# A graph attention layer on one core: the row of target numbers is read from PSUM instead of SBUF

**Profile.** How to read it: one execution, slowest core, us unless ns; L and a number is a source line. 1 busy time by engine, 2 the same in 40 slices (tenths; PEclk the granted TensorE clock), 3 DMA queues, 4 the chain that set the end, 5 groups by cost and what they waited for, 6 DMA issues and landing times.

```text
span 1155.3 us, 16836 instructions
## 1 busy us (share of the span) xinstructions
PE 898.5 (78%) x4885; PEld 726.4 (63%) x4885; DVE 740.9 (64%) x2628; ACT 461.1 (40%) x575; POOL 830.1 (72%) x897
## 2 busy tenths in 40 slices
PE   4613788878878887888888788788788788788786
PEld 3512567667666666666666666666676667666675
DVE  6964567576576576676575576675675666675663
ACT  4645244353253353353253253343443443443410
POOL 1757777777777777777777777777777777777760
PEclk8556779889888988989889889888988989889999
DMA  9576555656655655656556557556556557556540
GB/s 254 188 205 188 150 155 165 188 155 168 185 154 157 194 154 164 191 154 179 177 152 180 172 154 200 155 153 180 172 158 180 170 151 204 151 160 194 151 120 17
DMA packets 174533, 193.43 MB, mean 167 GB/s; under 512 B 124212, under 2 KB 139634, under 8 KB 173873
## 3 DMA queue, kind: packets, MB, share of 16 engines
q0 software_dynamic: 39888, 109.82, 33.9%
q1 hardware_dynamic: 131938, 82.16, 24.9%
q10 hardware_dynamic: 2682, 1.15, 0.5%
HBM read 179.97 MB, written 13.52 MB: 167 GB/s over the span
## 4 chain that ended last, share of the span: by engine, by line
POOL 66%; issue 22%; PE 4%; DVE 1%; DMA 0%; POOLq 0%; ACT 0%; ACTq 0%; DVEq 0%
POOL gathered_rows L852 66%; PE acc L893 3%; DVE wts L1058 1%; DMA gathered_rows<-node_table,index 0%; PE z_ps L926 0%; POOLq L850 0%; PE turn_bank L910 0%; PE aggT_ps L918 0%; DVE ef_a L1038 0%; POOLq L60 0%; ACT agg L994 0%; POOLq L759 0%; ACT ex L1001 0%; ACTq L782 0%; DVE o L1118 0%
## 5 line engine op out<-in xcount | busy, mean ns | idle before, releaser
L852 POOL DMA_INDIRECT gathered_rows<-node_table,index x831 | 798.5, 961 | 261.3 <-issue 252.9
L893 PE MATMUL acc<-gathered_rows,wts 128*128 128x257 f32 x2814 | 752.6, 426 | 120.8 <-DVE wts L1058 108.0
L893 PEld LDWEIGHTS acc<-gathered_rows,wts 128*128 128x128 f32 x2814 | 588.5, 215 | 239.7 <-DVE wts L1058 115.0
L1058 DVE TENSOR_SCALAR wts<-iota,rel,ex 128x128 f32<-128x128 f32 x1407 | 367.6, 364 | 14.0 <-ACT ex L1001 13.4
L979 ACT ACTIVATE apart<-dst_bc,id_now 128x2176 bf16<-128x2176 int16 x147 | 184.1, 1315 | 8.0 <-DMA dst_wide<-dst_pad 7.5
L984 ACT ACTIVATE is_dst<-apart,one_col 128x2176 bf16<-128x2176 bf16 x147 | 184.2, 1316 | 2.5 <-PE d_ps L879 0.5
L1001 ACT ACTIVATE ex<-below 128x17 f32<-128x17 f32 x49 | 10.7, 218 | 385.4 <-DVE below L1106 365.3
L1081 DVE TENSOR_TENSOR r<-gathered_rows,ee 128x17 f32<-128x17 f32 x49 | 9.0, 183 | 240.5 <-DMA gathered_rows<-node_table,index 240.5
L994 ACT ACTIVATE agg<-acc,den 128x256 f32<-128x256 f32 x49 | 23.2, 473 | 187.4 <-DVE den L1068 187.4
L910 PE MATMUL turn_bank<-ident,r 128*17 128x128 f32 x147 | 25.8, 287 | 71.6 <-DVE r L1081 58.0
L910 PEld LDWEIGHTS turn_bank<-ident,r 128*17 128x17 f32 x147 | 11.6, 99 | 88.4 <-DVE r L1081 67.3
(11 more groups left out here) (118 smaller groups left out, 412.7 us busy)
## 6 DMA issues: line engine op xcount, KB each, us to landing
dst_bc<-dst_pad SPq DMA_DIRECT2D x49, 544.0 KB
ef<-in_edge_attr SPq DMA_DIRECT2D x48, 544.0 KB
gathered_rows<-node_table,index POOLq DMA_INDIRECT x831
x_now<-in_x SPq DMA_DIRECT2D x48, 128.0 KB, 5.2
out<-o SPq DMA_DIRECT2D x48, 128.0 KB, 1.9
node_table<-gathered_rows SPq DMA_DIRECT2D x5, 1128.8 KB
x_all<-in_x SPq DMA_DIRECT2D x10, 560.0 KB
dst_wide<-dst_pad SPq DMA_DIRECT2D x49, 17.0 KB
```

Of the source, the lines that this page charges most:

```text
L852: pool.indirect_dma_start(out=rows[:, s, j, :], **on_row(table, index[:, s, j:j + 1])).then_inc(gathered[s], 16)
L893: mm = nc.tensor.matmul(acc[:, w.c % 2, 0:F + 1], wts[:, n, :], rows[0:CH, chunk // G % UNROLL, chunk % G, 0:F + 1], start=(n == first), s ...
L1058: ins = nc.vector.tensor_scalar(wts[:, n, :], iota[:, at:at + WN], rel[:, h, b:b + 1], ex[:, h, b:b + 1], ALU.is_equal, ALU.mult)
```

**Starting point.**

- median of 3 runs: 1155.35 us (1155.11 to 1160.58)
- the profiled execution, its own time: 1157.06 us
- its span in the profile: 1155.3 us
- granted TensorE clock, mean: 0.868 of full speed
- GpSimd (POOL) busy: 830.1 us (72%)
- TensorE (PE) busy: 898.5 us (78%)
- VectorE (DVE) busy: 740.9 us (64%)
- ScalarE (ACT) busy: 461.1 us (40%)
- chain that ended last: POOL 66%, issue 22%, PE 4%, DVE 1%

**Reference program.**

```python
h = jnp.maximum(_layernorm(x, axis=-1), 0.0)
z = h @ W.T
a_src, a_dst, a_e = A[0, :256], A[0, 256:512], A[0, 512:]
logits = z[src] @ a_src + z[dst] @ a_dst + e_feat @ a_e
e = jax.nn.leaky_relu(logits, 0.2)
m = jax.ops.segment_max(e, dst, num_segments=N)
ex = jnp.exp(e - m[dst])
denom = jax.ops.segment_sum(ex, dst, num_segments=N)
h_out = jax.ops.segment_sum((ex / denom[dst])[:, None] * z[src], dst, num_segments=N)
return x + h_out
```

**Patch.** The PSUM tile `ae_ps` becomes a whole bank, `held_ps`, of 512 float32 a partition. Its first 64 hold the attention vector as before, the next 384 a copy of `iota`, made once by VectorE ahead of the loop. The instruction that makes the weights (L1058 before, L1060 after) reads the row of target numbers from this copy. Its two scalars for each partition (the edge's target and its exponential) stay in SBUF, and so does its output.

```diff
--- before.py
+++ after.py
@@ -701,7 +701,8 @@
         three_ps = turn_bank[0:G, 0:3 * CH]
         wide_ps = three_ps[:, CH - HALO:2 * CH + HALO]
         top_ps = turn_bank[:, 3 * CH:3 * CH + G]
-        ae_ps = ps("ae_ps", [CH, FE])
+        held_ps = ps("held_ps", [CH, 512])
+        ae_ps, iota_ps = held_ps[:, 0:FE], held_ps[:, FE:FE + 3 * WN]
 
         d_made = sem("d_made")
         d_out = sem("d_out")
@@ -718,6 +719,7 @@
         ef_a_made = sem("ef_a_made")
         ee_made = sem("ee_made")
         ae_kept = sem("ae_kept")
+        iota_kept = sem("iota_kept")
         r_cleared = sem("r_cleared")
         r_made = sem("r_made")
         r_passed = sem("r_passed")
@@ -1035,7 +1037,7 @@
                                             ALU.subtract).then_inc(fall_made, 1)
                     if has(k, 0, NW):
 
-                        nc.vector.tensor_tensor(ef_a[:], ef[:, h], ae_ps[:].unsqueeze(1).broadcast_to([CH, G, FE]),
+                        nc.vector.tensor_tensor(ef_a[:], ef[:, h], ae_ps.unsqueeze(1).broadcast_to([CH, G, FE]),
                                                 ALU.mult).then_inc(ef_a_made, 1)
                     dve.wait_ge(fall_made, k.times(2, 1))
                     nc.vector.tensor_scalar(cut[:, h, :], fall[:], BIG, None, ALU.mult).then_inc(fall_made, 1)
@@ -1055,7 +1057,7 @@
                         kb, b = chunk_list[n]
                         h = (w.c + kb) % 2
                         at = WN * (1 - kb)
-                        ins = nc.vector.tensor_scalar(wts[:, n, :], iota[:, at:at + WN], rel[:, h, b:b + 1],
+                        ins = nc.vector.tensor_scalar(wts[:, n, :], iota_ps[:, at:at + WN], rel[:, h, b:b + 1],
                                                       ex[:, h, b:b + 1], ALU.is_equal, ALU.mult)
                     ins.then_inc(wts_made, 1)
 
@@ -1121,10 +1123,12 @@
 
                 def body():
                     nc.vector.memset(one_col[:], 1.0).then_inc(one_set, 1)
-                    nc.vector.tensor_copy(ae_ps[:], ae_bc[:]).then_inc(ae_kept, 1)
+                    nc.vector.tensor_copy(ae_ps, ae_bc[:]).then_inc(ae_kept, 1)
+                    nc.vector.tensor_copy(iota_ps, iota[:]).then_inc(iota_kept, 1)
                     nc.vector.memset(d_rows[:], 0.0).then_inc(d_rows_set, 1)
                     nc.vector.memset(r[:], 0.0).then_inc(r_cleared, 1)
                     dve.wait_ge(ae_kept, 1)
+                    dve.wait_ge(iota_kept, 1)
                     dve.wait_ge(r_cleared, 1)
                     numbers(Step(0))
                     numbers(Step(1))
```

**Outcome.** About level: a run takes 0.34% less time than it did.

With the row of target numbers in PSUM the kernel took 1153.17 us (median of 20 runs, 1150.60 to 1158.68), the kernel before 1157.25 us (median of 20 runs beside it, 1155.11 to 1160.80). The ratio is 0.9966 with a 95% interval of 0.9955 to 0.9977: faster by 0.34%, about 4.1 us.

A forecast was written before the change was run, and what follows sets the result against it. The prediction took GpSimd, issuing one gather after another, to bound the kernel. A loss of 1.2 us in the last window against 2 us counted of GpSimd's gain led to 1154.5 us, between 1147 and 1160.

The forecast's parts named there:

- GpSimd bounds the kernel almost to the end: From the first gather almost to the end: GpSimd's 831 issues of 961 ns set the pace, about 21.4 us a window.
- The price of a weight from PSUM: Weights on VectorE: 66 ns more each, from tensor_scalar 0.27 us against tensor_tensor 0.40 us; 1.9 us a window, 93 us in all.
- GpSimd's gain: Gather issues beside weights: 7 issues of 30 ns in 49 windows saved, up to 10 us, of which 2 us counted.
- a window has 4.9 us of slack: VectorE's wait for gathered rows, 4.9 us a window, absorbs the slower weights, 1.9 us a window, so GpSimd's pace stays.
- only the last window pays, 1.2 us: Last window, which no gather follows: slower weights add 0.5 us at the first seven, then about 0.7 us more.
- the kernel would take some 1164 us: Strongest way to slower: weights of about 450 ns use up the window's slack, last windows trail the gathers; slower had 0.13.
- The sum: Whole kernel: +1.2 us in the last window against 2 us counted of GpSimd's gain; 1154.5 us predicted.

**Why the prediction was right in direction and range, and two of its terms were not.**

The measured time was 1153.17 us for 1154.5 us predicted, inside the range from 1147 to 1160. The main cause of the gain: reading the row from PSUM takes VectorE out of its fast form (a weight every 256 ns from SBUF, every 319 ns from PSUM), and then it no longer delays GpSimd, whose gathers set the pace of the kernel. The 318 gather issues that ran beside weights took 970.6 ns on average before and 945.4 ns after, against 946 ns for an issue that meets nothing. From the first issue to the end of the last the gathers took 1043.4 instead of 1051.5 us.

- That GpSimd bounds the kernel almost to the end: right before the change, and only in part after it. GpSimd waited for nothing but its own issue gaps, 252.9 us before and 252.5 us after, and a saving of 25 ns an issue became 8 us. But the chain that ended last left the gathers at 1082 us before, and at 903 of 1148.8 us after; from there it ran over VectorE and TensorE.
- The price of a weight from PSUM, estimated at 66 ns from two other rows: right. Neighbouring weights started 256 ns apart before and 319 ns after, 63 ns more; the 29 of a window took 9.33 instead of 7.51 us. Neither of the two rows reads PSUM, so that the price fitted so well is in part luck. The Trainium skill, page VectorE: DVE Perf Modes, section Why PSUM operands drop a tier, says that any PSUM operand holds float32 to one element a cycle. The trace agrees in that these instructions became slower, by 63 ns for 128 elements.
- GpSimd's gain, put at up to 10 us of which 2 us were counted: the mechanism was right, the term was too small by a factor of four. It measured 8.0 us. The mean of all 831 issues, 961 ns against 946 for a free one, was the number to go by, split by whether a weight ran beside the issue: 7.8 of the 11.1 us lost from the second window on were lost there. The gain had been cut down because other windows showed the delay only in part; but each of the 48 windows that had issues beside its weights lost something, from 25 to 294 ns and 163 ns on average, against the 210 ns that were taken from a single window.
- That a window has 4.9 us of slack, so that only the last window pays, 1.2 us: this step failed. The end of the kernel, from the end of the last gather's issue, became 3.0 us longer. Only 0.44 us of it are the last window's own first weights, and 0.5 us the later landing of the last rows; 2.3 us are TensorE's lateness. It came 2.3 us late to turn the last window's logits, as it was still at work that the window before had left it. The slack of 4.9 us was a mean of the waits for gathered rows, and not what the path over VectorE and TensorE and back had to spare. Where no gather held that path back, it took 18.98 us a window before and 20.55 us after, against 21.5 and 21.3 us for the gathers of a window: some 2.5 us to spare before, and some 0.8 us after. With the change the wait for gathered rows fell to 2.6 us a window, the wait for TensorE behind it grew from 35.8 to 73.3 us in all, and eight more instructions in each window (2.1 to 2.6 us) made the kernel some 25 to 30 us slower, in one execution each.
- That the kernel would take some 1164 us if a weight from PSUM took 450 ns: too low by the prediction's own numbers. It would have been 5.5 us more for the 29 weights of a window, 0.6 us over a slack of 4.9 us, and some 30 us by the end. No run tried such a weight.
- The sum was -0.8 us and the change brought -4.1 us (0.9966, 0.9955 to 0.9977). Gain and loss were both taken too small, by 6 and 2 us. That the time itself came so close is in part luck: the two errors partly cancel, and the kernel before measured 1157.25 us in 20 runs, where the three runs that the prediction began from had 1155.35 us.

Three kernels were made to try the cause. With the row left in SBUF, but laid out so that the weights lose the fast form (315 ns apart), issues beside weights took 947.0 ns: not the place of the row matters, but the form. (The kernel as a whole took 0.9986 of before, 0.9969 to 1.0003: its gathers were 5.0 us shorter, its end 3.5 us longer.) Eight unused instructions of the same form, put where no weights run, made the issues beside them 970.9 ns when they read SBUF and 946.0 ns when they read PSUM: nothing else in the stretch of the weights is needed. The Trainium skill, page SBUF — State Buffer, section Who interferes with whom, says that tensor_scalar in its two-port mode and GpSimd take the same pair of ports in turns, and that the one which comes second waits until the other's instruction ends. The trace agrees that both sides wait: some weights took up to 569 ns instead of 340 before, and none over 411 ns after. But no weight waited for the whole of a 946 ns issue, and no run shows the ports themselves, or separates them from the quicker pace of the fast form.

That VectorE's slack gives the gain back is supported, not settled. With 56 of the 64 edge features left out, about 2 us less for VectorE in a window, the two kernels were 6.3 us apart instead of 4.1, and the end differed by 1.8 instead of 3.0 us; but their intervals do not exclude 4.1 us. Reading only the last two windows' weights from SBUF brought 0.9950 of before (0.9930 to 0.9970), which overlaps the change's own interval, and in its profile the end was no shorter (35.1 us): TensorE's granted clock fell to 0.50 in a place where it delayed the chain by 1.7 us. With the slow weights from SBUF the end was 35.1 us long as well, so it is not reading PSUM that lengthens it.

**What to carry to other kernels.**

Where GpSimd issues gathers back to back and sets the pace, look at the durations of its issues, split by what VectorE runs beside them: a mean of 971 ns beside one kind of instruction, where an issue that meets nothing takes 946, is a delay that could be taken away here on VectorE's side, for 63 ns an instruction. Before spending a mean wait as slack, follow the path through every engine that hands the work on: 4.9 us of waiting in a window on VectorE were some 2.5 us to spare, as TensorE stood in the same path. A loss of 25 ns on each of a few hundred issues of 946 ns is hard to size from one window, but it shows in the mean of all.

**What the runs showed of the hardware.**

The delay between VectorE's fast form and GpSimd's gather issue is small for each issue (25 ns on average for instructions of 340 ns), hits both engines, and depends on the shape of the operands: 43 groups of 3 numbers read into 129 written ones ran at 315 ns a weight and left the issues beside them at 947.0 ns, with all operands in SBUF.

The fast form is not all that delays GpSimd. With no instruction of VectorE beside it, no issue from the second window on took over 958 ns before or 957 ns after. Beside nothing but the tensor_tensor that joins the two scans (`top`, 128 elements on 17 partitions, both inputs in SBUF), issues took 966.8 ns on average before and 962.0 ns after, up to 1055 and 1037 ns; these are 15 and 11 issues, and small in the sum.

In the last windows TensorE's granted clock fell to half (0.50, 1.2 of 2.4 GHz) again and again. In the kernel with the last weights from SBUF it did so from 1097.6 to 1101.0 us, in which TensorE was busy throughout, and ten matmuls that this met took 3.86 instead of 2.17 us. They stood in the chain, so 1.7 us went to where the clock fell, against the 3.0 us that the change gave back at the end.
